# Expert stage of a gated two-layer Flamingo block: 39 groups of 256 slots with tables of expert and place, in place of 24 fixed groups of 512

## The edit

The groups are of 256 slots. After the routing, VectorE counts from the totals of each expert (base) how many blocks of 256 slots each expert needs, at least one for the first expert, and makes three tables for 39 groups: the group's expert, its block of slots, and its block of results. The number 39 is the most that 8192 tokens in 8 experts can need. A group that is past the last needed one is computed all the same, and its result goes to a block that is its own. SyncE reads the tables into registers and takes weights, biases, slots and results by them. Since the expert of a group is known on the chip only, the weights are loaded and split for every group, the split in four parts, with two raw buffers. Results that no group writes are read as zeros: eo_d is filled with zeros in the first stage, as slots_d is. Hidden values and up products have four buffers in place of two; the down product of a group accumulates in one bank with the three products each 256 wide, and its eviction is one addition for 128 slots in place of two. The loops are written out on all engines.

```diff
@@ -140,18 +121,22 @@
     F0 = b1_0.shape[2] * P
     FC = F0 // P
     CAP = -(-3 * N // (2 * E0))
-    G = CAP // 3
+    G = 256
     GT = G // P
-    NG = 3
+    BLOCKS = CAP // G
+    NH = (N - E0) // G + E0
+    OUT_BLOCKS = (E0 - 1) * BLOCKS + NH
     E1 = w1_1.shape[2]
     SOFT = float(DH) ** -0.5
     HP = 4
     FAR = float(1 << 20)
-    assert S == P and C == 2 and DH == 16 and CAP % (3 * P) == 0 and B % 8 == 0
+    assert S == P and C == 2 and DH == 16 and CAP % G == 0 and B % 8 == 0
     LEAD, TAIL, WARM, SPAN = 4, (13, 6), 16, 8
     CH = 4
 
     ATTENTION_WORDS = 18432
+    QK_AT, PROB_AT = 7950, 12558
+    PARTS = 4
     ZERO_PARTS = 12
     LAST_WEIGHTS, LAST_SPLIT = 2, 7
     F_AFTER = 67
...
@@ -282,22 +271,38 @@
         phase.close()
 
 
-        xg = psb("xg", [P, 2, GT, D])
+        xg = psb("xg", [P, 3, GT, D])
         xgt_hi = psb("xgt_hi", [P, 2, C, G], F32R)
         xgt_lo = psb("xgt_lo", [P, 2, C, G], F32R)
-        hid = psb("hid", [P, 2, G])
+        hid = psb("hid", [P, 4, G])
         hid_hi = psb("hid_hi", [P, FC, G], F32R)
+        eo = psb("eo", [P, 2, GT, D])
+        used = 3 * GT * D + 4 * C * G + 4 * G + FC * G + 2 * GT * D
+        psb("gap0", [P, QK_AT - used])
+        w_raw1 = psb("w_raw1", [P, 4096])
+        psb("gap2", [P, PROB_AT - QK_AT - 4096])
+        n_above = psb("n_above", [1, E0, BLOCKS])
+        n_blocks = psb("n_blocks", [1, E0])
+        n_unused = psb("n_unused", [1, E0 - 1])
+        n_below = psb("n_below", [1, E0 - 1, E0])
+        first_group = psb("first_group", [1, E0 - 1])
+        from_group = psb("from_group", [1, NH, E0 - 1])
+        skipped = psb("skipped", [1, NH, E0 - 1])
+        expert_f = psb("expert_f", [1, NH])
+        skips = psb("skips", [1, NH])
+        block_f = psb("block_f", [1, NH])
+        expert_of = psb("expert_of", [1, NH], I32)
+        block_of = psb("block_of", [1, NH], I32)
+        out_of = psb("out_of", [1, NH], I32)
+        tables = E0 * BLOCKS + E0 + E0 - 1 + (E0 - 1) * E0 + E0 - 1 + 2 * NH * (E0 - 1) + 6 * NH
+        psb("gap3", [P, 2048 - tables])
         hid_lo = psb("hid_lo", [P, FC, G], F32R)
-
-        taken = 2 * GT * D + 4 * C * G + 2 * G + 2 * FC * G
-        if taken < ATTENTION_WORDS:
-            psb("gap0", [P, ATTENTION_WORDS - taken])
-        eo = psb("eo", [P, 2, GT, D])
+        psb("gap4", [P, ATTENTION_WORDS - PROB_AT - 2048 - FC * G])
         w_hl = psb("w_hl", [P, 2, 2, 4096], F32R)
-        w_raw = psb("w_raw", [P, 4096])
-        b1_in = psb("b1_in", [P, 2, FC])
-        b2_in = psb("b2_in", [P, 2, D])
-        eo_sum = psb("eo_sum", [P, 2, D])
+        w_raw0 = psb("w_raw0", [P, 4096])
+        w_raws = (w_raw0, w_raw1)
+        b1_in = psb("b1_in", [P, 3, FC])
+        b2_in = psb("b2_in", [P, 3, D])
         phase.close()
 
 
@@ -396,9 +401,14 @@
 
 
         z = signals(
-            "z_", dict(xg_came=1, eo_stored=1),
-            dict(w_came=64, wh_done=1, wl_done=1, g_turned=C, xg_hi_done=C, xg_lo_done=C, up_done=FC, hid_done=FC,
-                 hid_hi_done=FC, hid_lo_done=FC, down_done=1, eo_half=GT, eo_done=GT))
+            "z_", {},
+            dict(wh_done=PARTS, wl_done=PARTS, g_turned=C, xg_hi_done=C, xg_lo_done=C, up_done=FC, hid_done=FC,
+                 hid_hi_done=FC, hid_lo_done=FC, down_done=1, eo_done=GT))
+        z.update({name: arrival("z_" + name, per, ring) for name, (per, ring) in
+                  dict(xg_came=(1, 3), eo_stored=(1, 2), w_came=(4, 2)).items()})
+        s_tables = sem("s_tables")
+        s_eo_zeroed = sem("s_eo_zeroed")
+        s_steps = sem("s_steps")
 
 
         f = signals(
...
-                    sp.wait_ge(z["wl_done"].of(e - 1), z["wl_done"].at(e - 1))
-                if (e - 1).begun:
-                    sp.wait_ge(z["wh_done"].of(e - 1), z["wh_done"].at(e - 1))
-                half = w_raw[:, 0:C * F0], w_raw[:, C * F0:2 * C * F0]
-                sp.dma_start(half[0], pick(w1_0, e).rearrange("p a n -> p (a n)")).then_inc(z["w_came"].sem, 16)
-                sp.dma_start(half[1], pick(w2_0, e).rearrange("p a n -> p (a n)")).then_inc(z["w_came"].sem, 16)
-
-                if At(e.pair, 3 * (e.off - 1) - 1, 6).begun:
-                    sp.wait_ge(z["eo_done"].of(At(e.pair, 3 * (e.off - 1) - 1, 6)), z["eo_done"].at(At(e.pair, 3 * (e.off - 1) - 1, 6)))
-                sp.dma_start(b1_in[:, e.parity, :], pick(b1_0, e)).then_inc(z["w_came"].sem, 16)
-                sp.dma_start(b2_in[:, e.parity, :], pick(b2_0, e)).then_inc(z["w_came"].sem, 16)
+            def expert_at(g):
+                return sp.value_load(expert_of[0:1, g.off:g.off + 1], min_val=0, max_val=E0 - 1) if g.off else 0
+
+            def block_at(g):
+                return sp.value_load(block_of[0:1, g.off:g.off + 1], min_val=0, max_val=E0 * BLOCKS - 1) if g.off else 0
+
+            def out_at(g):
+                return sp.value_load(out_of[0:1, g.off:g.off + 1], min_val=0, max_val=OUT_BLOCKS - 1) if g.off else 0
+
+            def weights(g):
+                if (g - 2).begun:
+                    sp.wait_ge(z["wh_done"].of(g - 2), z["wh_done"].at(g - 2))
+                    sp.wait_ge(z["wl_done"].of(g - 2), z["wl_done"].at(g - 2))
+                e = bass.ds(expert_at(g), 1)
+                raw = w_raws[g.parity]
+                sp.dma_start(raw[:, 0:C * F0], w1_0[e].rearrange("e p c f -> p (e c f)")).then_inc(z["w_came"].of(g), 16)
+                sp.dma_start(raw[:, C * F0:2 * C * F0], w2_0[e].rearrange("e p c f -> p (e c f)")).then_inc(z["w_came"].of(g), 16)
+
+                if (g - 3).begun:
+                    sp.wait_ge(z["eo_done"].of(g - 3), z["eo_done"].at(g - 3))
+                sp.dma_start(b1_in[:, g.off % 3, :], b1_0[e].rearrange("e p c -> p (e c)")).then_inc(z["w_came"].of(g), 16)
+                sp.dma_start(b2_in[:, g.off % 3, :], b2_0[e].rearrange("e p c -> p (e c)")).then_inc(z["w_came"].of(g), 16)
 
             def layer1_weights():
                 sp.wait_ge(s_padded, 3)
...
@@ -516,6 +536,10 @@
                         part = s.off
                         sp.dma_start(slots_tiles[:, part * zero_part:(part + 1) * zero_part, :],
                                      zeros[:].unsqueeze(1).to_broadcast([P, zero_part, D])).then_inc(s_zeroed, 16)
+                    if n == 0 and ZERO_PARTS <= s.off < 2 * ZERO_PARTS:
+                        part = s.off - ZERO_PARTS
+                        sp.dma_start(eo_tiles[:, part * zero_part:(part + 1) * zero_part, :],
+                                     zeros[:].unsqueeze(1).to_broadcast([P, zero_part, D])).then_inc(s_eo_zeroed, 16)
                     if n == 1 and s.known and s.off >= F_AFTER - 4:
                         fstep(At(0, s.off - F_AFTER))
                     if s.known and s.off == -1:
...
-                        if (g - 2).begun:
-                            sp.wait_ge(z["g_turned"].of(g - 2), z["g_turned"].at(g - 2))
-                        sp.dma_start(xg[:, g.parity], pick(slots_v, g)).then_inc(z["xg_came"].of(g), 16)
+                        if (g - 3).begun:
+                            sp.wait_ge(z["g_turned"].of(g - 3), z["g_turned"].at(g - 3))
+                        sp.dma_start(xg[:, g.off % 3], slots_v[bass.ds(block_at(g), 1)].rearrange("g p t d -> p (g t) d"))\
+                            .then_inc(z["xg_came"].of(g), 16)
 
                     slots(At(0, 0))
+                    sp.wait_ge(s_eo_zeroed, 16 * ZERO_PARTS)
+                    sp.wait_ge(s_tables, 3)
+                    slots(At(0, 1))
 
                     sp.wait_ge(y["pr_done"].of(At(0, B - 1)), y["pr_done"].at(At(0, B - 1)))
+                    weights(At(0, 1))
                     attention_weights(1)
 
-                    def estep(e, g, t):
-                        if (g + 1).within(E0 * NG):
-                            slots(g + 1)
-                        if t == 0 and (e + 1).within(E0):
-                            weights(e + 1)
+                    for n_g in range(NH):
+                        g = At(0, n_g)
+                        if (g + 2).within(NH):
+                            slots(g + 2)
+                            weights(g + 2)
                         sp.wait_ge(z["eo_done"].of(g), z["eo_done"].at(g))
-                        sp.dma_start(pick(eo_v, g), eo[:, g.parity]).then_inc(z["eo_stored"].of(g), 16)
-
-                    run_experts(sp, E0, estep)
-                    for g in (E0 * NG - 2, E0 * NG - 1):
+                        sp.dma_start(eo_v[bass.ds(out_at(g), 1)].rearrange("g p t d -> p (g t) d"), eo[:, g.parity])\
+                            .then_inc(z["eo_stored"].of(g), 16)
+
+                    for g in (NH - 2, NH - 1):
                         sp.wait_ge(z["eo_stored"].of(At(0, g)), z["eo_stored"].at(At(0, g)))
 
             run_steps(sp, B, 4, 5, 11, fstep, SPAN, start=B + TAIL[1] - F_AFTER)
...
@@ -886,11 +915,13 @@
 
                 run_steps(act, B, LEAD, TAIL[n], WARM, step, None)
                 if n == 0:
```

(167 more changed lines are left out.)

10 lines of the change are left out of this document (6 added, 4 removed).

## What the kernel has to compute

```python
def _L0_ffn_ref(x, router_w, w1, b1, w2, b2):
    ...
    C = max(math.ceil(CAPACITY_FACTOR * N / E), 1)
    x_flat = x.reshape(N, D)
    logits = x_flat @ router_w.T
    probs = jax.nn.softmax(logits, axis=-1)
    chosen_e = jnp.argmax(probs, axis=-1)
    chosen_p = jnp.max(probs, axis=-1)
    onehot = jax.nn.one_hot(chosen_e, E, dtype=jnp.float32)
    pos = jnp.take_along_axis(jnp.cumsum(onehot, axis=0), chosen_e[:, None], axis=1)[:, 0] - 1.0
    pos = pos.astype(jnp.int32)
    kept = pos < C
    pos_c = jnp.clip(pos, 0, C - 1)
    buf = jnp.zeros((E, C, D), dtype=x.dtype).at[chosen_e, pos_c].add(x_flat * kept[:, None].astype(x.dtype))
    h = jax.nn.gelu(jnp.einsum('ecd,edf->ecf', buf, w1) + b1[:, None, :], approximate=False)
    eo = jnp.einsum('ecf,efd->ecd', h, w2) + b2[:, None, :]
    y = eo[chosen_e, pos_c] * (chosen_p * kept.astype(x.dtype))[:, None]
    return y.reshape(B, T, D)
```

## Baseline

| what | value |
|---|---|
| time, median of 3 runs (lowest to highest) | 2283.8 us (2282.38 to 2287.07) |
| profiled execution: time, span | 2282.22 us, 2280.4 us |
| granted TensorE clock, mean | 0.983 |
| busy share of the span: PE, DVE, ACT, POOL | 95%, 76%, 54%, 57% |
| expert stage, from about 570 to 1132 us, 850 to 1126 us of it: busy PE, DVE, ACT | 275.99, 167.08, 88.04 us of 276 |
| the same stretch: granted clock, DMA share | 1.00, 0.20 |

### Its profile

One profiled execution on the slowest core, in us unless ns is written; L12 is line 12 of the kernel. 1 busy time (PEld: TensorE's weight loads), 2 busy tenths in 40 slices (PEclk: granted clock), 3 DMA queues, 4 the chain that ended last, 5 costly groups with the idle time before them and its releaser, 6 DMA issues.

```text
span 2280.4 us, 54116 instructions
## 1 busy us (share of the span) xinstructions
PE 2163.2 (95%) x18768; PEld 1805.4 (79%) x18768; DVE 1727.3 (76%) x4618; ACT 1228.6 (54%) x2527; POOL 1300.2 (57%) x2248
## 2 busy tenths in 40 slices
PE   7999999996999999999789999999899999999996
PEld 5888888885788888888677888888777777777775
DVE  5888888885565757565579888888578888888886
ACT  4766666664332323233256666666556666666663
POOL 5788878876000000000077777777478888888886
PEclk9999999998999999999989999999999999999999
DMA  6422222221222212221132222222100000000000
GB/s 234 150 67 63 63 65 67 67 64 54 91 95 77 95 38 95 77 95 38 57 129 69 70 72 76 70 70 69 50 17 29 29 29 28 28 28 28 28 24 17
DMA packets 125440, 148.70 MB, mean 65 GB/s; under 512 B 13834, under 2 KB 117522, under 8 KB 122772
## 3 DMA queue, kind: packets, MB, share of 16 engines
q1 hardware_dynamic: 119060, 128.84, 17.4%
q0 software_dynamic: 6144, 16.79, 2.3%
HBM read 86.86 MB, written 58.72 MB: 64 GB/s over the span
## 4 chain that ended last, share of the span: by engine, by line
PE 66%; DVE 12%; POOL 10%; issue 6%; DMA 3%; ACT 2%; POOLq 0%; SPq 0%; ACTq 0%; DVEq 0%
PE ps L1224 12%; PE ps L1093 9%; PE ps L1238 8%; PE ps L1078 5%; PE ps L1240 4%; PE ps L1032 4%; DVE u2g L1298 3%; PE ps L1169 3%; PE ps L1181 3%; PE ps L992 3%; PE ps L1125 2%; DVE h_st L1267 2%; PE ps L945 2%; POOL h_rs L622 2%; POOL k_rs L583 2%
## 5 line engine op out<-in xcount | busy, mean ns | idle before, releaser
L671 POOL COPY slot_in<-slot_all 128x1 int32<-128x1 int32 x64 | 12.4, 193 | 567.3 <-DMA eo_d<-eo 567.3
L916 ACT ACTIVATE hid<-ps,b_in 128x512 f32<-128x512 f32 x192 | 132.4, 690 | 361.5 <-PE ps L1224 338.7
L1367 DVE TENSOR_REDUCE nmax<-ps 128x16 f32<-128x2048 f32 x128 | 292.5, 2285 | 35.6 <-PE ps L1049 35.3
L849 ACT ACTIVATE prob_t<-ps 128x2048 f32<-128x2048 f32 x128 | 241.0, 1882 | 78.3 <-PE ps L1032 78.3
L1238 PE MATMUL ps<-w_hl,hid_hi 128*128 128x512 f32 x768 | 269.6, 394 | 0.0
L1224 PE MATMUL ps<-xgt_hi,w_hl 128*128 128x512 f32 x768 | 243.3, 393 | 1.5 <-DVE xgt_lo L1568 1.5
L992 PE MATMUL ps<-w2f,a_t 128*128 128x256 f32 x1024 | 241.8, 379 | 0.0
L992 PEld LDWEIGHTS ps<-w2f,a_t 128*128 128x128 f32 x1024 | 194.5, 190 | 27.0
L1240 PE MATMUL ps<-w_hl,hid_lo 128*128 128x256 f32 x768 | 214.9, 280 | 0.0
L761 ACT ACTIVATE z<-ps,h_rs 128x256 f32<-128x256 f32 x256 | 123.7, 563 | 165.4 <-POOL h_rs L626 165.4
L645 POOL TENSOR_TENSOR km_r<-qk,cst 128x512 fp32r<-128x512 f32 x128 | 133.8, 1045 | 131.1 <-ACT qk L839 131.0
(11 more groups left out here) (207 smaller groups left out, 6226.1 us busy)
## 6 DMA issues: line engine op xcount, KB each, us to landing
c_t<-in_ctx_in_dram SPq DMA_DIRECT2D x128, 128.0 KB
w_raw<-in_w_dram SPq DMA_DIRECT2D x16, 1024.0 KB, 7.9
x_d<-x SPq DMA_DIRECT2D x128, 128.0 KB, 2.4
slots_d<-zeros SPq DMA_DIRECT2D x12, 1024.0 KB, 6.2
xg<-slots_d SPq DMA_DIRECT2D x24, 512.0 KB, 4.6
eo_d<-eo SPq DMA_DIRECT2D x24, 512.0 KB, 3.2
x_in<-in_x_dram SPq DMA_DIRECT2D x64, 128.0 KB, 2.1
x_in<-x_d SPq DMA_DIRECT2D x64, 128.0 KB, 3.2
```

The lines of the kernel that those rows point to most:

```text
L849: nc.scalar.activation(prob_t[:].rearrange("p a k -> p (a k)"), scores.rearrange("p a k -> p (a k)"), ACT.Exp, scale=SOFT).then_inc(y["exp ...
L916: nc.scalar.activation(hid[:, fc % 2, :], ps[:, 4 + fc % 2, 0:G], ACT.Gelu, bias=b1_in[:, e.parity, fc:fc + 1]).then_inc(z["hid_done"].sem, 1)
L1367: nc.vector.tensor_reduce(nmax[:, b.parity, :, 0:4], scores.rearrange("p a (r k) -> p a r k", k=P), AX_X, ALU.max, negate=True).then_inc(y ...
```

## Expected

VectorE, not TensorE, was to bound the expert stage: 39 groups x 12.7 us = 495 us, 55 us less than the 550 before, giving 2229 us for the kernel, range 2192 to 2262.

## Measured

Change in run time: -4.2%.

The kernel takes 2187.66 us (median of 4 runs, 2185.27 to 2190.12) where the kernel before takes 2283.34; the ratio is 0.9577, 95% interval 0.9562 to 0.9592. The spans of the two profiled executions, 2183.5 and 2280.4 us, differ by 96.9 us.

What follows compares the result with a forecast made beforehand.

Steps and rivals of the forecast that it cites:

- TensorE sets the pace before the change: Expert stage before: TensorE starts a group of 512 slots every 22.9 us without a gap; 24 groups make 550 us.
- TensorE's own need of 11.6 us per group after it: Expert stage after: up and down products about 5.5 us each, with four transposes about 11.6 us; 452 us in all.
- VectorE needs 12.7 us and takes over the pace: Expert stage after: casts, subtractions, evictions and weight splits sum to 12.3 us, with gaps 12.7; 39 groups make 495 us.
- the 55 us of the forecast: Expert stage: predicted saving, 495 us at VectorE's pace against 550 us before.
- The weights, 2 MB for each group, arrive in time: Expert stage loads: two transfers land in 7.9 us, asked for more than a group ahead, so should be in time.
- ScalarE needs some 9 us and follows: Expert stage after: ScalarE, with its 3.6 us weight split, needs some 9 us per group and does not set the pace.
- The stage's head and tail hardly move: Start and end of the expert stage: hardly any change, as the tables are computed while the scatter drains.
- The other side (a chain of turns over 14.1 us): Expert stage: mutual delays or chained engine turns, say 14.6 us per group; stage 569 us, kernel about 2303; slower 0.07.

## Review

### Why the prediction gave only half the gain

The main cause of the measured gain is that nine of 48 groups of 256 slots are no longer computed, in a stage whose pace TensorE sets before and after. With the change's code and operand places, but all 48 groups, the kernel took 2292.3 us, with 39 groups 2187.7: the nine groups are 104.6 us. Everything else in the change together costs about 10 us, since that kernel with all 48 groups was 0.44% slower (0.27% to 0.61%) than the kernel before. That cost hangs on where the operands lie in SBUF: with some tiles 32 bytes up and others 32 bytes down, the kernel with all 48 groups took 2282.5 us and was level with the kernel before (ratio 0.9999, 0.9989 to 1.0009), and nine groups fewer were worth 105.4 us there. The kernel before was not run at shifted places, so what the new form costs when both have their best places is not shown.

The forecast was 41 us too long. VectorE's pace was put 0.88 us above the one that was measured for a group (12.7 and 11.82 us), which makes 34 us over 39 groups, and the head and tail came out 7.7 us shorter.

- **TensorE sets the pace before the change: right.** Its products had no gap, 22.9 us for 512 slots.
- **TensorE's own need of 11.6 us per group after it: nearly right.** It is 11.82 us. An up product of 256 columns comes every 118.7 ns (48 take 5.70 us), and two of them, 237 ns, are more than one of 512 at 228 ns (10.93 us / 48). So halving the width does not halve the time. Two groups of 256 cost 23.65 us where one of 512 cost 22.91, 0.46 us more in the up and 0.28 in the down products; over all 48 groups that is 18 us, and a shorter head and tail give back some 8 of them. The trace of before had the narrow product too, since its down products come in pairs of 512 and 256 columns (start us, us, what):

```profile
1071.44 0.87 PE ps L1202 x8
1072.32 0.23 PE ps L1238
...
1083.42 10.95 PE ps L1224 x48
```

  The 32 pairs from 1072.32 to 1083.42 take 0.347 us each; less 228 ns for the wide one, that is an estimated 119 ns for the narrow one.
- **VectorE needs 12.7 us and takes over the pace: wrong, and the step that failed.** The forecast let VectorE set the pace. The estimate added the recorded durations (12.3 us) and 0.4 us for gaps between dependent steps. The durations of single instructions came out as forecast: 1219 ns for a quarter of the weights, 425 ns for a subtraction of 256. But they overlap. Four subtractions of 1219 ns take 4.62 us and not 4.88. A cast of 0.29 and its subtraction of 0.42 us repeat every 0.66 us, though the second waits for the first: the next cast, which waits for nothing, starts 80 ns before the subtraction ends in the records. So VectorE's own pace is 8 x 0.665 for the hidden values, 4.54 to the start of what follows the weights, and 1.33 for the turned slots and the evictions, 11.19 us. With 16 of TensorE's 96 products left out, so that VectorE did set the pace, a group took 11.17 us (and the kernel 2158.2). That is below TensorE's 11.82, so TensorE kept the pace, and its own saving appeared (the stage's products run for 462.8 us in place of 552.0) and not the 55 us of the forecast.
- **Could it have been seen before?** Yes, in the trace of the kernel before. From 850 to 1126 us its VectorE groups that the forecast used (66.5, 40.7, 20.4 and 13.3 us) and these two

```profile
L1592 DVE TENSOR_TENSOR eo_sum<-ps,b_in 128x256 f32<-128x256 f32 x48 | 20.0, 417 | 87.1 <-PE ps L1240 87.1
...
L1568 DVE TENSOR_TENSOR xgt_lo<-ps,xgt_hi 128x512 fp32r<-128x512 f32 x22 | 14.1, 682 | 0.0
```

  add up to 175.0 us, while the same stretch's busy time, in which an instant counts once, is

```profile
850.00:1126.00 276.00, 275.99 (x1441) 235.04 (x1440) 167.08 (x313) 88.04 (x122) 0.00 (x0) 1.00 0.20 69
```

  167.08 us. Eight microseconds of overlap in 313 instructions were in sight. That is 25 ns for each, and 24 of them in a group would have brought 12.3 us to 11.7, about level with TensorE's 11.6. The starts say more, since in most of that stretch VectorE also waits (start us, us, what):

```profile
1063.72 0.42 DVE L1580 CAST hid_hi<-hid 128x512 fp32r<-128x512 f32 x1
1064.17 0.69 DVE L1582 TENSOR_TENSOR hid_lo<-hid,hid_hi 128x512 fp32r<-128x512 f32 x1
1064.78 0.42 DVE L1580 CAST hid_hi<-hid 128x512 fp32r<-128x512 f32 x1
```

  The subtraction starts 0.03 us after its cast ends, and the next cast 0.08 us before the subtraction ends. With 16 such early starts and 8 such late ones in a group, an estimate is 12.3 - 1.28 + 0.24 = 11.3 us, below TensorE's 11.6.
- **What an instruction more costs VectorE.** With TensorE relieved, splitting four subtractions into eight cost 11.7 us, 77 ns for each added instruction (68 ns by the trace, 4.89 us in place of 4.62 for all), where the recorded durations would give 147 (8 x 683 less 4 x 1219 ns, over four). With TensorE's products all there, the same edit cost nothing (2185.3 us beside 2187.7). The Trainium skill, "Vector Engine (DVE) Microarchitecture Reference", section "Measured stream behaviour on trn2", gives about 75 ns per instruction after queue overlap, on top of 1.04 ns per column; the trace and the times agree, with 68 and 77 ns.
- **The weights, 2 MB for each group, arrive in time: right.** The DMA share rose from 0.20 to 0.67, a transfer of 1 MB landed in 6.7 us, it was asked for some 14 us before ScalarE first read it, and from 600 to 1000 us no engine waited for one.
- **ScalarE needs some 9 us and follows: right, and a little high.** It was busy 8.1 us of a group.
- **The stage's head and tail hardly move: not so.** They are 7.7 us shorter together, of which 2.5 us is the scatter's end, which varies from run to run.
- **The other side (a chain of turns over 14.1 us): did not happen.** From 600 to 1000 us no engine waited for slots, weights or a store, SyncE stood still for 205 of the 400 us until the next result was ready, and the chain never left TensorE.

What stays open is why TensorE's spacing depends on where its operands lie; that it does is shown below.

### What to carry to other kernels

When the question is which of two busy engines sets the pace, don't add up the recorded durations of the one that is to take over: take the starts from one instruction to the next where the engine does not wait, since back-to-back instructions overlap in the records; that their sum exceeds the engine's busy time in a stretch is a first sign of it. An engine at 96% busy is not yet the one that sets the pace; the wait list is what says so, and taking work from the other engine shows how near it is (here 11.17 against 11.82 us). Where a stage's bounding engine goes through a fixed capacity, count what is really filled: the work that is left out pays in full as long as the repeated loads and splits fit in the shadow of the engine that bounds.

### What the runs showed of the hardware

The spacing of TensorE's products depends on where the operands lie in SBUF. With the same 39 groups and the same instructions, moving the turned slots and the high hidden values up by 32 bytes, and the split weights and low hidden values down by 32 bytes, took the up products from 5.70 to 5.46 us for 48 (118.7 to 113.7 ns each) and the down products from 5.69 to 5.65, at a granted clock of 1.00; the kernel went from 2187.7 to 2177.1 us. With all 48 groups the two placements gave 2292.3 and 2282.5 us, with the same two spacings. Slower was the placement in which slots, weights and high hidden values start at multiples of 64 bytes and the low hidden values 32 bytes off one. The raw weights, the results, the biases and the tiles of the other stages moved too. In the kernel before all tiles that the up and down products read start at multiples of 64 bytes. Which of the tiles matters, and whether it is TensorE's own reads or other engines' traffic beside them, was not tried. The Trainium skill, "TensorE: Matmul & The Clock Gate", section "Back-to-back issue gap", gives 262 cycles at 2.4 GHz for an isolated product of 256 columns, which is 109 ns; in this stream both placements lie above it, by 4.5 and 9.5 ns.
